# Rotary rows made two sequences ahead in two sets of tiles, with projections and vector work dealt out anew over the head steps

**Profile.** The page is one execution under the profiler, slowest core; times in us unless marked ns, Lnnn a source line. Parts: engine busy times, 40 slices in busy tenths (PEclk is TensorE's granted clock), DMA queues, the critical chain, the costliest instruction groups (busy, mean ns, idle before and its releaser), DMA issues. The chain is left out here.

```text
span 1449.5 us, 28926 instructions
## 1 busy us (share of the span) xinstructions
PE 1250.8 (86%) x8166; PEld 748.9 (52%) x8166; DVE 1090.7 (75%) x4443; ACT 791.3 (55%) x1734; POOL 713.7 (49%) x1155
## 2 busy tenths in 40 slices
PE   5884986488999999999999999999999967884994
PEld 4663765234555555555555555555555525663773
DVE  6996786357878878878877877878877717995984
ACT  5884564215555555555555555555555536883663
POOL 3775577224444444444444444444444313774675
PEclk9997999669999999999999999999999988997998
DMA  5453664255556556456456456456456313443662
GB/s 193 152 178 122 171 191 126 76 123 144 137 135 169 136 133 172 132 133 176 132 133 174 130 136 176 125 136 178 126 136 165 78 45 113 151 136 120 191 195 88
DMA packets 151007, 205.14 MB, mean 142 GB/s; under 512 B 19946, under 2 KB 125954, under 8 KB 150722
## 3 DMA queue, kind: packets, MB, share of 16 engines
q1 hardware_dynamic: 121282, 118.04, 27.1%
q0 software_dynamic: 28416, 84.19, 22.9%
q10 hardware_dynamic: 1152, 1.07, 0.2%
HBM read 82.84 MB, written 72.13 MB: 107 GB/s over the span
## 5 line engine op out<-in xcount | busy, mean ns | idle before, releaser
L1287 ACT ACTIVATE at_probs<-bank 128x512 f32<-128x512 f32 (+1 forms) x768 | 390.9, 526 | 396.6 <-PE bank L1398 395.4
L1119 DVE CUSTOM_DVE_ANT_0 at_masked<-bank,at_causal 128x128 bf16<-128x128 f32 (+3 forms) x1024 | 462.4, 482 | 105.6 <-PE bank L1382 102.2
L1011 POOL TENSOR_SCALAR_AFFINE_SELECT at_probs<-at_probs 128x256 f32<-128x256 f32 x512 | 197.0, 408 | 490.5 <-ACT at_probs L1287 489.7
L1396 PE MATMUL bank<-at_qs,at_ks_hi 97*128 97x512 f16 (+3 forms) x1024 | 309.9, 303 | 13.9 <-ACT at_probs L1287 11.3
L1398 PE MATMUL bank<-at_qs,at_ks_lo 96*128 96x512 f16 (+3 forms) x1024 | 281.9, 301 | 0.0
L1382 PE MATMUL bank<-at_ks_hi,at_qs 96*128 96x128 f16 (+3 forms) x1024 | 266.6, 302 | 13.6 <-issue 11.6
L687 PE MATMUL bank<-ffn_we,f_sxT 128*128 x576 | 159.1, 400 | 9.5 <-issue 8.2
L1396 PEld LDWEIGHTS bank<-at_qs,at_ks_hi 97*128 97x128 f16 x1024 | 99.2, 97 | 124.6 <-issue 55.8
L1412 PE MATMUL bank<-at_probs,at_v 128*32 128x512 f32 (+3 forms) x2048 | 154.1, 442 | 3.8 <-DVE at_res L1156 2.3
L294 POOL DMA_INDIRECT routed<-f_rows,f_row_i x128 | 126.9, 992 | 61.1 <-issue 36.9
L1398 PEld LDWEIGHTS bank<-at_qs,at_ks_lo 96*128 96x128 f16 x1024 | 101.0, 99 | 95.3 <-issue 48.8
(11 more groups left out here) (140 smaller groups left out, 2041.9 us busy)
## 6 DMA issues: line engine op xcount, KB each, us to landing
f_srow<-routed SPq DMA_DIRECT2D x144, 130.0 KB, 2.3
at_qs<-at_rot_q POOLq DMA_DIRECT2D x64, 256.0 KB, 3.3
at_ks_hi<-at_rot_k_hi POOLq DMA_DIRECT2D x64, 256.0 KB, 4.4
at_ks_lo<-at_rot_k_lo POOLq DMA_DIRECT2D x64, 256.0 KB, 5.4
f_x<-in_x SPq DMA_DIRECT2D x16, 512.0 KB, 4.1
at_x<-x SPq DMA_DIRECT2D x16, 512.0 KB, 5.2
scratch_k_hi<-at_k_hi SPq DMA_DIRECT2D x32, 256.0 KB, 4.4
scratch_k_lo<-at_k_lo SPq DMA_DIRECT2D x32, 256.0 KB, 3.7
```

The source lines that it names most:

```text
L1011: nc.gpsimd.affine_select(out=tiles, in_=tiles, compare_op=ALU.is_ge, fill=0.0, base=0, pattern=[[0, 2], [1, P]], channel_multiplier=-1).t ...
L1119: last = nc.vector.tensor_tensor_reduce(masked[:, (p - (p > 2)) % 2, at:at + n], bank[:, at:at + n], causal[:, T - n:T], 1.0, MASKED, ALU. ...
L1287: nc.scalar.activation(probs[:, g % 2, hq, at:at + n], SC[(s + j) % 2][:, 0:n], ACT.Exp, scale=SCALE).then_inc(probs_ready, 1)
L1396: nc.tensor.matmul(bank[:, at:at + n], ks_hi[:, slot, keys], qs[:, slot, kt * P:T], start=True, stop=False)
```

**Starting point.**

| what | value |
|---|---|
| median of 3 runs | 1450.85 us (1449.72 to 1450.98) |
| the profiled execution | 1451.23 us, span of its trace 1449.5 us |
| TensorE matmul busy | 1250.8 us, 86% of the span |
| VectorE busy | 1090.7 us, 75% |
| ScalarE busy | 791.3 us, 55% |
| GpSimd busy | 713.7 us, 49% |

**Computes.**

```python
c_kv = x @ W_kv_down                                   # 256 -> 128
k_rope = _rotary_apply(c_kv @ W_k_rope, cos, sin)      # 32 features, one set for all heads
k = (c_kv @ W_k_up).reshape(Bb, Tt, NH, HD)            # 16 heads of 16
v = (c_kv @ W_v_up).reshape(Bb, Tt, NH, HD)
q = (x @ W_q).reshape(Bb, Tt, NH, HD)
q_rope = _rotary_apply(x @ W_q_rope, cos, sin)
scores = jnp.einsum('bqhd,bkhd->bhqk', q, k)
scores = scores + jnp.einsum('bqr,bkr->bqk', q_rope, k_rope)[:, None]
scores = jnp.where(causal[None, None], -jnp.inf, scores / math.sqrt(HD + D_R))
w = jax.nn.softmax(scores, axis=-1)
attn = jnp.einsum('bhqk,bkhd->bqhd', w, v).reshape(Bb, Tt, D_MODEL)
return attn @ W_o
```

**Patch.**

`rot_q`, `rot_k_hi` and `rot_k_lo` have two sets, used by even and odd sequences. The rotary projection comes third in a sequence's list of projections and is made two sequences ahead (head step 11); VectorE's three rotations go to the end of step 11 and to step 12, ScalarE's roundings to steps 12 and 13 and to step 0 of the next sequence, GpSimd's remainders to steps 13 and 14. The loads of the rotary rows are issued ahead of the mask in steps 4, 8, 12 and 0. The input transposes move from step 9 to 8, the `U_CKV` projection from 10 to 9, `U_Q1` from 2 to 1, the first half of `U_V` from 3 to 2. The input of a sequence is loaded earlier in SyncE's order. Ahead of the first sequence the rotary rows of two sequences are made instead of one.

```diff
@@ -773,9 +773,9 @@
         k_lo = sb("k_lo", [P, DC, T], F16)
         turned = sb("turned", [2 * R, 2, T])
         rot = sb("rot", [2 * R, T])
-        rot_q = sb("rot_q", [2 * R, T], F16)
-        rot_k_hi = sb("rot_k_hi", [2 * R, T], F16)
-        rot_k_lo = sb("rot_k_lo", [2 * R, T], F16)
+        rot_q = sb("rot_q", [2 * R, 2, T], F16)
+        rot_k_hi = sb("rot_k_hi", [2 * R, 2, T], F16)
+        rot_k_lo = sb("rot_k_lo", [2 * R, 2, T], F16)
         v = sb("v", [P, 2, TT, NH, 2 * HD])
 
         qs = sb("qs", [KC + 1, NH, T], F16)
...
@@ -834,7 +834,7 @@
 
 
 
-        U_XT, U_CKV, U_Q0, U_K, U_QKR, U_Q1, U_V = (0, 1), 2, 3, (4, 5), 6, 7, (8, 9)
+        U_XT, U_CKV, U_QKR, U_Q0, U_K, U_Q1, U_V = (0, 1), 2, 3, 4, (5, 6), 7, (8, 9)
         U_Q = (U_Q0, U_Q1)
         N_U = 10
 
...
@@ -849,11 +849,12 @@
         N_ROPE = 3
 
 
-        LATE = {(1, 0): (U_QKR, 0), (1, 1): (U_QKR, 1), (2, 0): (U_Q1, 0), (2, 1): (U_Q1, 1), (3, 1): (U_V[0], 0), (6, 1): (U_V[1], 0)}
-        EARLY = {(9, 0): (U_XT[0], 0), (9, 1): (U_XT[1], 0), (10, 0): (U_CKV, 0), (10, 1): (U_CKV, 1),
-                 (13, 0): (U_Q0, 0), (13, 1): (U_Q0, 1), (14, 1): (U_K[0], 0), (15, 1): (U_K[1], 0)}
-        LATE_COPY = {(2, 2): U_Q1, (3, 2): U_V[0], (6, 2): U_V[1]}
-        EARLY_COPY = {(9, 1): U_XT[0], (9, 2): U_XT[1], (10, 2): U_CKV, (13, 2): U_Q0, (14, 2): U_K[0], (15, 2): U_K[1]}
+        LATE = {(1, 0): (U_Q1, 0), (1, 1): (U_Q1, 1), (2, 1): (U_V[0], 0), (6, 1): (U_V[1], 0)}
+        EARLY = {(8, 0): (U_XT[0], 0), (8, 1): (U_XT[1], 0), (9, 0): (U_CKV, 0), (9, 1): (U_CKV, 1),
+                 (11, 0): (U_QKR, 0), (11, 1): (U_QKR, 1), (13, 0): (U_Q0, 0), (13, 1): (U_Q0, 1),
+                 (14, 1): (U_K[0], 0), (15, 1): (U_K[1], 0)}
+        LATE_COPY = {(1, 2): U_Q1, (2, 2): U_V[0], (6, 2): U_V[1]}
+        EARLY_COPY = {(8, 1): U_XT[0], (8, 2): U_XT[1], (9, 2): U_CKV, (13, 2): U_Q0, (14, 2): U_K[0], (15, 2): U_K[1]}
         OUTPUT = {(5, 1): (0, 0), (5, 2): (0, 1), (7, 0): (1, 0), (7, 1): (1, 1)}
 
         def pj(b, u):
...
@@ -945,8 +946,6 @@
                     load_max(b, 1)
                     if b + 1 < NB:
                         write_k(b + 1)
-                    if b + 2 < NB:
-                        load_x(b + 2)
                     if b + 1 < NB:
                         write_q(b + 1)
                     load_max(b, 2)
...
@@ -959,6 +958,8 @@
                     if not first:
                         sp.wait_ge(y_stored, 16 * b)
                     sp.dma_start(res[:], xv[b]).then_inc(res_loaded, 16)
+                    if b + 3 < NB:
+                        load_x(b + 3)
                     if b + 1 < NB:
                         load_max(b + 1, 0)
                         load_stack(b + 1, 2, False)
...
@@ -969,6 +970,7 @@
                 for g in range(3):
                     load_stack(0, g, True)
                 load_max(0, 0)
+                load_x(2)
                 for b in range(NB):
                     body(b)
                 store(NB - 1, True)
...
@@ -1013,28 +1016,29 @@
 
                 def load_rope(b, g):
                     pool.wait_ge(rot_parted, N_ROT * (b + 1))
+                    pool.wait_ge(rot_hi_ready, 3 * (b + 1))
                     if b:
                         pool.wait_ge(sc_ready, N_SC * (b - 1) + 3 * GH * (g + 1))
                     for dst, r in ((qs, rot_q), (ks_hi, rot_k_hi), (ks_lo, rot_k_lo)):
                         pool.dma_start(dst[HR:KC, g * GH:(g + 1) * GH, :],
-                                       r[:].unsqueeze(1).broadcast_to([2 * R, GH, T])).then_inc(rope_loaded[g], 16)
+                                       r[:, b % 2, :].unsqueeze(1).broadcast_to([2 * R, GH, T])).then_inc(rope_loaded[g], 16)
 
                 def body(b):
                     for s in range(NH):
+                        if s == 0:
+                            load_rope(b, 3)
+                        if b + 1 < NB and s in (4, 8, 12):
+                            load_rope(b + 1, s // GH - 1)
                         if b + 2 < NB and s == 5:
                             ln(b + 2)
                         mask(b, s)
-                        if s == 0:
-                            load_rope(b, 3)
-                        if b + 1 < NB:
-                            if s in (3, 4):
+                        if b + 2 < NB:
+                            if s in (13, 14):
                                 pool.wait_ge(probs_masked, 2 * (NH * b + s + 1))
-                            if s == 3:
-                                part_rotary_q(b + 1)
-                            if s == 4:
-                                part_rotary_k(b + 1)
-                            if s in (5, 8, 12):
-                                load_rope(b + 1, s // GH - 1)
+                            if s == 13:
+                                part_rotary_q(b + 2)
+                            if s == 14:
+                                part_rotary_k(b + 2)
 
                 ln(0)
                 part_rotary_q(0)
...
@@ -1043,6 +1047,8 @@
                 ln(1)
                 for g in range(1, 3):
                     load_rope(0, g)
+                part_rotary_q(1)
+                part_rotary_k(1)
                 for b in range(NB):
                     body(b)
 
...
@@ -1084,6 +1090,7 @@
                         dve.wait_ge(pj_free[bank], before + 1)
                         if b:
                             dve.wait_ge(rot_parted, N_ROT * b)
+                            dve.wait_ge(rot_hi_ready, 3 * b)
                         nc.vector.tensor_tensor(rot[:], turned[:, 0, :], turned[:, 1, :], ALU.add).then_inc(rot_ready, 1)
 
                 def second_part(b, u):
...
@@ -1175,18 +1182,16 @@
                                     invert(*before)
                                 if j == 1:
                                     normalise(*before)
-                            if b and (s, j) == (3, 1):
+                            if b and (s, j) == (4, 0):
                                 turn_back(b - 1, 3)
                             if (s, j) == (10, 0):
                                 turn_back(b, 1)
                             if b and (s, j) in ((6, 0), (8, 0)):
                                 output(b - 1, (s - 6) // 2)
                             if b + 1 < NB:
-                                if s == 2:
-                                    rotate(b + 1, j)
                                 if (s, j) == (0, 0):
                                     second_part(b + 1, U_K[1])
-                                if (s, j) == (3, 0):
+                                if (s, j) == (2, 0):
                                     second_part(b + 1, U_Q1)
                             if b + 2 < NB:
                                 if s == 4:
...
@@ -1196,6 +1201,8 @@
                                         ln_combine(b + 2)
                                 if s == 7 and j < 2:
                                     ln_apply(b + 2, j)
+                                if (s, j) in ((11, 2), (12, 0), (12, 1)):
+                                    rotate(b + 2, (s - 11) * (j + 1))
                                 if (s, j) == (14, 0):
                                     second_part(b + 2, U_Q0)
                                 if (s, j) == (15, 0):
...
@@ -1210,17 +1217,19 @@
                     ln_apply(0, half)
                 dve.wait_ge(w_loaded, 16 * N_W_LOADS)
                 dve.wait_ge(set_up, 2)
+                for part in range(3):
+                    rotate(0, part)
                 second_part(0, U_Q0)
                 for u in U_K:
                     second_part(0, u)
-                for part in range(3):
-                    rotate(0, part)
                 second_part(0, U_Q1)
                 for half in range(2):
                     ln_statistics(1, half)
                 ln_combine(1)
                 for half in range(2):
                     ln_apply(1, half)
+                for part in range(3):
+                    rotate(1, part)
                 second_part(1, U_Q0)
                 second_part(1, U_K[0])
                 for g in range(2):
...
@@ -1269,11 +1276,11 @@
 
                 def first_rotary_part(b, part):
                     if part == 0:
-                        if b:
+                        if b > 1:
                             for g in range(NG):
-                                act.wait_ge(rope_loaded[g], 16 * N_ROPE * b)
+                                act.wait_ge(rope_loaded[g], 16 * N_ROPE * (b - 1))
                         act.wait_ge(rot_ready, b + 1)
-                    dst = (rot_q[0:R, :], rot_k_hi[0:R, :], rot_k_hi[R:2 * R, :])[part]
+                    dst = (rot_q[0:R, b % 2, :], rot_k_hi[R:2 * R, b % 2, :], rot_k_hi[0:R, b % 2, :])[part]
                     src = (rot[0:R, :], rot[R:2 * R, :], rot[R:2 * R, :])[part]
                     nc.scalar.activation(dst, src, ACT.Copy).then_inc(rot_hi_ready, 1)
 
...
@@ -1294,12 +1301,15 @@
```

(39 more changed lines are left out.)

**Outcome.** The edit saved 1.6% of the run time.

The changed kernel takes 1428.08 us (median of 4 runs, 1425.53 to 1429.35) beside 1450.33 us before: 0.9844 of the time, 95% interval 0.9827 to 0.9861, or 22.3 us less. Its profiled execution took 1427.96 us with a span of 1426.2 us.

A forecast was written before the change was run, and what follows sets the result against it. TensorE was taken to set the attention phase's pace, busy 51.20 of 53 us, so only its waits could go. 7 (rotary rows) + 9 (exponentials) + 5 (refilling) - 3 (bare steps) = 18 us less: 1433 us, range 1424 to 1446.

The forecast's parts named there:

- the wait at step 8 is for the rotary rows; issued in step 4 they land in time, 7 us: Head step 8, next sequence's first maxima: TensorE's 0.50 us wait goes if loads precede the mask in step 4; 7 us gained.
- exponentials wait behind the roundings, 9 us and 5 more for refilling: ScalarE's roundings between exponentials hold up TensorE; in steps 12 and 13 they are covered: 9 us gained, some 5 more.
- the 5 us of refilling: TensorE's pipeline refilling after each wait for exponentials: some 5 us more gained, an estimate.
- ScalarE's 0.51 us wait for VectorE's sum: At 662.50 us, where ScalarE rounds rotary rows for 0.63 us between exponentials, it also waits 0.51 us for VectorE's sum.
- the wait for the transposed input stays, since the distance is one step as before: Input transposes and the projection that reads them remain one step apart, so TensorE's 5.5 us of waiting stay.
- with step 3 and step 10 bare, the round through ScalarE shows, 3 us lost: Step 3 loses its projection; with bare steps there and at 10 the round through ScalarE shows: 3 us lost, an estimate.
- the strongest way to a loss: VectorE falls behind in steps 10 to 12, holds the maxima's banks; every sequence loses 2 us, about 1462 us.
- 0 to 3 us ahead of the first sequence, partly repaid: Rotary rows for a second sequence ahead of the first may cost 0 to 3 us, partly repaid inside the first sequence.
- 4.1 us wait that was put down to the start: Longest of TensorE's 14 waits with no releaser shown, 11.6 us in all; taken as the start, leaving 7.5 us in sequences.

**Why the prediction was right, and where its sum was not.**

Forecast were 1433 us, range 1424 to 1446, and 18 us of gain; measured were 1428.08 us and 22.3 us. Direction and range held. The terms of the sum did not all hold, and their errors largely cancelled.

**The main cause.** TensorE sets the pace of the attention phase, and each of 13 like sequences fell from 54.55 to 52.94 us since short waits of two kinds left TensorE. The first kind hangs on when the rotary rows are rounded and loaded: with ScalarE's roundings, GpSimd's remainders and the loads put back to their late places in the changed kernel, a sequence took 53.95 us, 1.01 more. The second hangs on where the input transposes lie: with the transposes and the projection that reads them put back one step, a sequence took 53.58 us, 0.64 more; and that move alone, in the kernel before, made a sequence 0.65 us shorter. 1.01 and 0.64 make 1.65, beside 1.61 measured, which leaves next to nothing for the other projections' new places and for the input's earlier load; no run undoes these by themselves. So of the gain of a sequence about three fifths are the rotary rows and two fifths the transposes.

**Step: "the wait at step 8 is for the rotary rows; issued in step 4 they land in time, 7 us". Right.** That wait (11.6 us in 14 times before, 7.5 of it in the 13 like sequences) is not there after. From the kernel with the transposes' move alone to the changed one, steps 5 to 8 fell by 0.50 us in each of 13 sequences, 6.5 us. But the prediction spoke of the issue alone, and the making counts as well. With the loads alone put back to step 5, behind the mask, TensorE waited again in 4 places, 3.9 us in all, nearly all of it in the first sequence and one other; a sequence took 53.12 us in the mean instead of 52.94. With the roundings and remainders late as well, the wait was back in 14 places, 7.8 us in all. The rows were late because GpSimd takes the remainders behind its masks of steps 3 and 4, and between them and the issue at 671.5 us it had the next input's deviation and one more mask to make. GpSimd's timeline in the kernel before:

```profile
663.34 0.77 POOL L1011 TENSOR_SCALAR_AFFINE_SELECT at_probs<-at_probs 128x256 f32<-128x256 f32 x2 [2.75 <-ACT at_probs L1287]
664.19 1.15 POOL L994 TENSOR_TENSOR at_rot_q<-at_rot,at_rot_q 32x512 f16<-32x512 f32 x1
665.91 0.77 POOL L1011 TENSOR_SCALAR_AFFINE_SELECT at_probs<-at_probs 128x256 f32<-128x256 f32 x2 [0.57 <-ACT at_probs L1287]
666.76 2.38 POOL L1001 TENSOR_TENSOR at_rot_k_lo<-at_rot,at_rot_k_hi 32x512 f16<-32x512 f32 x2
...
671.53 0.71 POOL L1019 DMA_DIRECT2D at_qs<-at_rot_q  x1
```

**Step: "exponentials wait behind the roundings, 9 us and 5 more for refilling". Right in mechanism, too large.** Of the 10.7 us waited for exponentials before, 8.5 lay in sequences with roundings and went; steps 1 to 4 fell by 0.69 us a sequence beside the projection that left, some 10 us in 14. So the 9 us were right, and of the 5 us of refilling only about 1 showed. Three ScalarE copies of the same shape at the old places, read by nobody, brought back 0.65 us per sequence, all but 0.02 of it in steps 1 to 4; with the roundings themselves put back these steps took 0.87 us more. The prediction also pointed to ScalarE's 0.51 us wait for VectorE's sum (7.1 us in 14 times before). It isn't needed: neither the idle copies nor the roundings put back have such a wait in front of them, and the exponentials were held up all the same. That steps 12 and 13 cover the rounding came true: in the changed kernel ScalarE sits idle for 1.9 us ahead of it, until VectorE's sum is done, while TensorE is busy with a weighing, and steps 13 to 0 grew by only 0.13 us. A rounding of 32x512 takes 0.63 us and an exponential of 128x512 0.60 us, so a quarter of the partitions made the rounding no shorter. The Trainium skill, in "VectorE: DVE Perf Modes", section on the TRN2 errata, gives ScalarE's cost by the elements along a row and a fixed part, (224 + 512) cycles at 1.2 GHz from SBUF, an estimate of 0.61 us; the trace agrees with 0.63 us.

**Step: "the wait for the transposed input stays, since the distance is one step as before". Wrong.** The distance in steps is the same, but between step 8 and step 9 lies the weighing (the matmuls of probabilities with values), 2.36 us of TensorE's time, and between 9 and 10 there is none. ScalarE's second copy of the transposes ended at 666.7 us and TensorE asked for it at 668.80. This is 0.37 us of a sequence. Another 0.27 us came in steps 5 to 8: with the transposes among its blocks of scores step 8 is no longer bare, and the weighing's wait of 0.18 us for VectorE's output sum went too. Together 0.64 us per sequence, 9 us in all, were counted as nothing.

**Step: "with step 3 and step 10 bare, the round through ScalarE shows, 3 us lost". The size fits, the cause does not.** In the changed kernel nine of the ten waits for exponentials lie in the last sequence, so the bare steps show next to none. What a sequence lost lies elsewhere: 0.13 us in steps 13 to 0, which went when the roundings were taken out of them again, and about 0.09 us in steps 9 to 12, with a new wait of 0.25 us for VectorE's maxima at the end of step 12, where the rotations now lie (3.2 us in 13 sequences). That is some 3 us, so the term came true by luck. VectorE falling behind in these steps was the strongest way to a loss, and it showed only in this size. The 1462 us named for it don't follow from the kernel before: 2 us more in each of 14 or 15 sequences would be about 1480 us.

**Step: "0 to 3 us ahead of the first sequence, partly repaid". Right, and its return was undersized.** From the set-up's first matmul to the first weighing it is 73.27 before and 74.48 us after. But the 4.1 us wait that was put down to the start lay in the first sequence's step 8, at the same matmul as the waits for rotary rows of the other sequences; behind it the granted clock was 0.50, from 347 to 350 us. The first sequence fell by 6.9 us, 5.3 more than the others, and 5.6 us came back with the roundings, remainders and loads late.

**Not foreseen: 5.1 us given back in the 15th sequence.** It went from 44.13 to 49.27 us. The change issues rotary rows ahead of the mask, and so at the same moment as a small row of maxima; the row's write and the load that waits for it were 8.1 us apart, 2.9 us in the kernel before, TensorE waited 2.3 us, and behind the wait it ran at about half its clock for some 7 us. With the loads behind the mask the sequence took 44.00 us. In twelve of the 13 sequences before it the write and the load were 6.0 to 7.1 us apart as well, but these sequences have projections in steps 9 to 12, and TensorE did not wait for the row.

Together: 14 sequences at 1.61 us and 5.3 us more in the first, less 5.1 us in the 15th and 1.2 us in the set-up, make 21.5 us. The forecast came near it because 9 us of transposes that were not counted stand against some 4 us too many for refilling, and the first sequence's gain against the 15th's loss.

**What to carry to other kernels.**

When a piece of work is moved, count the time of the engine that waits between the move's two ends, and not the steps: a long matmul burst that happens to lie there hides the copy for nothing. Where two engines hand blocks to and fro through two banks, idle time of the one need not be room for more work: ScalarE was busy 56% of a sequence, and three copies of 0.63 us still cost 0.65 us. So place such a piece where the partner engine has a long burst of its own. And a change that issues large loads earlier has to be read at the place where the schedule is thinnest, the last sequences, for what those loads now collide with.

**What the runs showed of the hardware that was not expected.**

The small DMAs that write the row of maxima, 4 KB each, landed after 1.3 to 3.4 us in the kernel before, median 1.8, and after 1.3 to 8.1 us, median 3.5, in the changed one. With the rotary loads alone put back behind the mask the median was 2.3 and the longest 3.7 us, so most of the delay comes from when other loads leave. The Trainium skill, in "DMA: Bandwidth & Descriptors", section "Queues, rings and completion order", says that a DMA engine serves its queues in turn, a packet at a time, which fits a small row on SyncE's queue held up by loads on GpSimd's; no run here shows the turns themselves.

Behind the 2.3 us wait for that row, in the 15th sequence, TensorE's granted clock fell to the lower level. Stretches of the changed kernel (length, busy times of TensorE, its weight loads, VectorE, ScalarE, GpSimd, then the granted clock, DMA share and GB/s):

```profile
1093.00:1098.00 5.00, 3.63 (x24) 1.74 (x22) 4.79 (x20) 2.98 (x7) 2.66 (x7) 1.00 0.38 100
1098.00:1102.00 4.00, 3.11 (x13) 1.66 (x13) 1.21 (x6) 1.34 (x3) 1.48 (x3) 0.61 0.70 203
1102.00:1106.00 4.00, 4.00 (x30) 1.15 (x32) 0.98 (x3) 0.24 (x1) 0.77 (x2) 0.54 0.55 127
1106.00:1110.00 4.00, 4.00 (x36) 1.94 (x28) 3.50 (x16) 2.62 (x6) 0.82 (x2) 1.00 0.37 99
```

0.54 is near the lower of the two levels, 1.2 of 2.4 GHz; from 1099 to 1105 us it was 0.50. A weighing that takes 2.36 us at the full clock took 3.96 us there, and with a wait of 2.3 us the sequence lost 5.1.

Two other runs had the same wait at another length. With three idle ScalarE copies added it was 1.7 us, the granted clock behind it 0.68 in the mean of 4 us, and the sequence took 47.07 us. With the transposes put back one step it was 1.2 us, the clock stayed at 1.00, and the sequence took 45.12 us, 1.1 more than the 44.00 us without the wait. The stretch behind the wait, in this order:

```profile
1111.00:1115.00 4.00, 4.00 (x37) 1.25 (x35) 1.52 (x5) 0.64 (x2) 0.77 (x2) 0.68 0.81 186
1110.00:1114.00 4.00, 4.00 (x45) 1.80 (x44) 2.31 (x10) 1.21 (x4) 0.77 (x2) 1.00 0.78 163
```
